# Chunk 9's evictions ahead of the next tile's split, and the attention row normalisation behind h in chunks 7 and 9

**Profile.** The page is one execution under the profiler, slowest core; times in us unless marked ns, Lnnn a source line. Parts: engine busy times, 40 slices in busy tenths (PEclk is TensorE's granted clock), DMA queues, the critical chain, the costliest instruction groups (busy, mean ns, idle before and its releaser), DMA issues.

```text
span 1959.3 us, 22663 instructions
## 1 busy us (share of the span) xinstructions
PE 1737.0 (89%) x7616; PEld 1364.0 (70%) x7616; DVE 1225.0 (63%) x1916; ACT 668.7 (34%) x1195; POOL 756.2 (39%) x870
## 2 busy tenths in 40 slices
PE   6873989989898898989889798998989998989897
PEld 2332867767686776768777686776768777868686
DVE  4656574847648575674847657484765757575744
ACT  3442433242233423323242343324224333333332
POOL 2321344343344434334343344433434343334344
PEclk9996999989899998989989899998989999999999
DMA  7412210302121121211202121030212111111110
GB/s 218 138 65 76 76 54 33 113 28 81 49 91 60 38 96 34 86 54 54 98 22 92 38 103 54 33 118 22 89 41 75 54 60 54 54 54 54 55 43 22
DMA packets 78265, 131.32 MB, mean 67 GB/s; under 512 B 15667, under 2 KB 16190, under 8 KB 78150
## 3 DMA queue, kind: packets, MB, share of 16 engines
q1 hardware_dynamic: 78150, 129.88, 20.1%
HBM read 79.51 MB, written 50.34 MB: 66 GB/s over the span
## 4 chain that ended last, share of the span: by engine, by line
PE 56%; DVE 25%; issue 8%; ACT 6%; POOL 2%; SPq 1%; DMA 1%; DVEq 0%; POOLq 0%; ACTq 0%
PE gate_ps L1328 12%; PE up_ps L1328 11%; PE up_ps L1333 6%; PE gate_ps L1333 5%; PE y_ps L1350 5%; DVE y_acc L1035 5%; PE y_ps L1354 5%; DVE two L959 3%; PE bank L1266 3%; DVE ffn_x L1006 3%; DVE chan L933 3%; PE bank L1271 2%; DVE silu_up L1023 2%; PE bank L1296 1%; PE y_ps L1305 1%
## 5 line engine op out<-in xcount | busy, mean ns | idle before, releaser
L543 POOL TENSOR_TENSOR h<-silu_up,h 128x512 fp32r<-128x512 f32 x176 | 234.0, 1330 | 699.4 <-ACT h L710 699.4
L1328 PE MATMUL gate_ps<-ffn_x,gu_w 128*128 128x512 f32 x1408 | 380.1, 415 | 1.7 <-ACT ffn_x L696 1.7
L1035 DVE SCALAR_TENSOR_TENSOR y_acc<-y_ps,dn_scale,y_acc 128x512 f32<-128x512 f32 x480 | 328.8, 740 | 34.5 <-PE y_ps L1354 34.5
L1328 PE MATMUL up_ps<-ffn_x,gu_w 128*128 128x512 f32 x1408 | 347.9, 389 | 0.0
L1328 PEld LDWEIGHTS gate_ps<-ffn_x,gu_w 128*128 128x128 f32 x1408 | 281.8, 203 | 63.1 <-issue 2.1
L710 ACT ACTIVATE h<-silu_up 128x512 fp32r<-128x512 f32 x176 | 111.3, 632 | 561.8 <-DVE silu_up L1023 561.8
L1328 PEld LDWEIGHTS up_ps<-ffn_x,gu_w 128*128 128x128 f32 x1408 | 264.3, 188 | 55.2
L528 POOL TENSOR_TENSOR y_acc<-y_part,y_acc 128x512 f32<-128x512 f32 x160 | 211.1, 1319 | 236.4 <-ACT y_part L726 236.4
L1350 PE MATMUL y_ps<-h,dn_w 128*128 128x512 f32 x704 | 226.8, 437 | 82.9 <-DVE y_acc L1035 80.2
L1014 DVE SCALAR_TENSOR_TENSOR silu_up<-gate_ps,silu_up 128x512 f32<-128x512 f32 x176 | 120.9, 687 | 225.6 <-ACT silu_up L703 225.3
L1350 PEld LDWEIGHTS y_ps<-h,dn_w 128*128 128x128 f32 x704 | 130.8, 198 | 133.1 <-issue 88.9
(11 more groups left out here) (123 smaller groups left out, 2073.7 us busy)
## 6 DMA issues: line engine op xcount, KB each, us to landing
rows<-in_L_attn_u_dram SPq DMA_DIRECT2D x64, 256.0 KB, 5.8
ug_scratch<-ugo SPq DMA_DIRECT2D x64, 256.0 KB, 2.8
chan<-ug_scratch SPq DMA_DIRECT2D x64, 256.0 KB, 4.5
xb<-in_L_attn_u_dram SPq DMA_DIRECT2D x64, 256.0 KB, 3.7
xnew_scratch<-xb SPq DMA_DIRECT2D x64, 256.0 KB, 3.0
xb<-xnew_scratch SPq DMA_DIRECT2D x32, 256.0 KB, 2.6
two<-xnew_scratch SPq DMA_DIRECT2D x32, 256.0 KB, 3.3
out_dram<-xb SPq DMA_DIRECT2D x32, 256.0 KB, 2.0
```

Of the source, the lines that this page charges most:

```text
L543: nc.gpsimd.tensor_tensor(H2[:, q % 2, :], S[:, q % 2, :], H1[:, q % 2, :].bitcast(F32), ALU.subtract).then_inc(S_["h2_ok"], 1)
L1035: nc.vector.scalar_tensor_tensor(out=acc[:, c_, :], in0=yps[c_][:, :], scalar=dscale[:, c_, i:i + 1], in1=acc[:, c_, :], op0=ALU.mult, op1 ...
L1328: nc.tensor.matmul(dst[:, :], w[:, k, col:col + P], X1[:, k, :], start=(k == 0 and w is W1), stop=False)
```

**Starting point.**

- median of 3 runs: 1961.52 us (1961.17 to 1964.54)
- the profiled execution's own time: 1961.03 us
- its span: 1959.3 us
- mean granted TensorE clock: 0.94 of full
- busy: TensorE, VectorE, ScalarE, GpSimd: 1737.0 (89%), 1225.0 (63%), 668.7 (34%), 756.2 (39%) us
- waits of TensorE, by who ended them: `down` (line 1350) for VectorE's y_acc (line 1035): 80.2 us in 32 waits, longest 5.2
- the same: transposes of the second norm (line 1296) for ScalarE's chan (line 687): 50.9 us in 12 waits, longest 4.9
- the chain that ended last: TensorE 56%, VectorE 25%, issue 8%, ScalarE 6%

**Computes.**

```python
h = layernorm(x) * (1 + ca) + sa
g = sigmoid(h @ gate_w.T + gate_b);  u_g = h * g
s = G * cumsum(b * u_g / G)                     # a scan over time, G = cumprod(tanh(a))
x = x + ga * (c * s + d_eff * u_g)              # d_eff = d + low_rank(mean of u_g over time)
h = layernorm(x) * (1 + cb) + sb
gate, up = h @ w_gu.T                           # 1408 columns each, weights dequantised from FP4
y = (silu(gate) * up) @ w_down.T
out = x + gb * y / rms(y)
```

**Patch.** VectorE and ScalarE call `evict` of chunk 9 (NCH - 2) at the end of the step, ahead of `split_x`, instead of at the start of the next step. `norm_rows` of half 0 moves from chunk 9, ahead of `chunk_h`, to the end of chunk 7; half 1 stays at the end of chunk 9. GpSimd's `rstd_a` moves with them: rows 0 and 1 to the end of chunk 7, rows 2 and 3 to the end of chunk 9.

```diff
--- before.py
+++ after.py
@@ -573,24 +573,21 @@
                         add_part(n - 1, NCH - 1)
                     if i >= 3:
                         add_part(n, i - 2)
-                    if with_next and i == 9:
-                        rstd_a(n + TPB + 1, 0)
-                        rstd_a(n + TPB + 1, 1)
                     if i == 1 and n:
                         for s in range(NSUB):
                             final(n - 1, s)
                         for s in range(NSUB):
                             add_out(n - 1, s)
                     chunk_h2(n, i)
-                    if with_next and i == 9:
-                        rstd_a(n + TPB + 1, 2)
-                        rstd_a(n + TPB + 1, 3)
                     if with_a and i in (2, 3):
                         for e in (2 * i - 4, 2 * i - 3):
                             h_sum(n + TPB, e)
                     if with_p:
                         for s in {6: (0, 1), 7: (2,), 8: (3,)}.get(i, ()):
                             rstd_p(n + 1, s)
+                    if with_next and i in (7, 9):
+                        rstd_a(n + TPB + 1, i - 7)
+                        rstd_a(n + TPB + 1, i - 6)
 
             def h_sum(m, e):
 
@@ -823,7 +820,6 @@
                 m, r = n + TPB, n + 1
                 for i in range(NCH):
                     if i == 0 and n:
-                        evict(n - 1, NCH - 2)
                         evict(n - 1, NCH - 1)
                     if i >= 2:
                         evict(n, i - 2)
@@ -849,6 +845,7 @@
                         if i == 9:
                             for c_ in range(DC):
                                 h_evac(r, c_, (j + 1) % TPB)
+                evict(n, NCH - 2)
                 if with_p:
                     for c_ in range(DC):
                         split_x(r, c_, True)
@@ -856,7 +853,6 @@
             last = NB * TPB - 1
             for n in range(NB * TPB):
                 step(n, n % TPB, n + TPB <= last, n + 1 <= last)
-            evict(last, NCH - 2)
             evict(last, NCH - 1)
             final(last)
 
@@ -1184,8 +1179,6 @@
                     if with_p and i == 5:
                         scan(r, 2, (j + 1) % TPB)
                         scan_tail(r, 1)
-                    if with_next and i == 9:
-                        norm_rows(m + 1, 0)
                     chunk_h(n, i)
                     if with_a and i in (2, 3):
                         for e in (2 * i - 4, 2 * i - 3):
@@ -1214,8 +1207,9 @@
                             add_x(r, 3)
                             norm_p(r, 2, after=3)
                             norm_p(r, 3)
-                    if with_next and i == 9:
-                        norm_rows(m + 1, 1)
+                    if with_next and i in (7, 9):
+                        norm_rows(m + 1, (i - 7) // 2)
+                evict(n, NCH - 2)
                 if with_p:
                     for c_ in range(DC):
                         split_x(r, c_)
```

**Effect.** The kernel now needs 6.2% less time.

The changed kernel took 1841.39 us (median of 4 runs, 1839.15 to 1843.08) against 1962.51 us for the kernel before (4 runs, 1961.17 to 1964.54): a ratio of 0.9381, 95% interval 0.9365 to 0.9398, so 121 us less. The forecast was 1830 us.

A forecast was written before the change was run, and what follows sets the result against it. TensorE was taken to set the end, losing time at boundaries and in chunk 9's normalisation. The sum was 1961.5 - 105 (evictions) - 28 (normalisation) = 1828 us, predicted as 1830 us, between 1795 and 1870.

The forecast's parts named there:

- The prediction's first step: At 15 boundaries, chunk 9's evictions go ahead of VectorE's second split: about 7 us each, 105 us.
- That the normalisation's move would give little: With VectorE nearly full in chunk 7, TensorE loses 1.5 to 2 us in chunk 8, about 2 in 9.
- That this move was worth 28 us: Ending chunk 9's 4.51 us wait and slow matmuls, less new losses: 2 to 3 us net, 11 times, 28 us.
- The clock: Matmuls slowed behind waits: some 2 us of each boundary's gain, and most of the normalisation's 28 us.
- The way by which the time might have ended on the other side: Gate projection waits for delayed splits as `down` does now, chunks 7-9 net lose 1.5 us: about 1978 us, chance 0.03.

**Why the prediction was right, and 11 us too low.**

The main cause of the 121 us is the place of VectorE's evictions of chunk 9. Before, they stood behind the second split of the next tile, which takes VectorE 4.22 us; `down` of chunk 10 needs the accumulators' banks empty, and so TensorE waited 5.2 us at each of 15 boundaries. With the evictions moved alone the kernel took 1863.19 us against 1963.19: 100 us, 83% of the gain of the whole change. With VectorE's three evictions moved and ScalarE's fourth left where it was, 94 us of that was there already. Of the 11 us by which the forecast was too low, about 5 belong to the evictions and 6 to the normalisation.

- The prediction's first step, that the evictions could start as soon as chunk 9's `down` had filled the banks, so that chunk 10's `down` followed at once and the split moved out of TensorE's way: right, at 105 us forecast and 100 measured. TensorE's wait at the boundary fell from 5.16 to 0.26 us. The next gate projection was to end 7.6 us after chunk 9's `down` began, and with the evictions moved alone it ended 7.7 us after, at all 15 boundaries. What was too high is the time of before: the forecast took one boundary, of a step with a normalisation, for all 15. The 11 of that kind took 14.8 us in the mean and gained 7.1, but the four others took 13.9 and gained only 6.2, since TensorE was back at or near full clock there when the next step began. That makes 103 us; where the last 3 us to the measured 100 went is not shown.
- That the normalisation's move would give little, since VectorE is nearly full in chunks 7 to 9: right in the outcome. Chunk 9 got 4.07 us shorter and chunk 8 3.31 us longer, where losses of 1.5 to 2 us in chunk 8 and 2 us in chunk 9 were forecast. That VectorE has no room there is in part argued. With chunk 6's evictions put ahead of the normalisation the wait of 1.7 us passed from the evictions to the product of gate and sigmoid, and the kernel took 1841.83 us, the same. But VectorE is not busy all that time: of the 5.5 us for which the first half of the normalisation holds it in the step read, it waits 1.9 us for GpSimd's reciprocal roots (1.00 and 0.93 us). An order that fills these idle times was not tried.
- That this move was worth 28 us: the term that was mis-sized. Alone it gave 27.8 us (1935.44 us), but on top of the evictions only 21.8 (1863.19 to 1841.39). The prediction added two gains that overlap. By chunk: alone, the move shortens the start of the next step by 0.57 us (from 8.94 to 8.37 us); with the evictions in place, where that stretch has no wait and no lowered clock left, it lengthens it by 0.38 (8.04 to 8.42). VectorE comes to the boundary later: in the steps looked at it starts the last product 0.62 us after chunk 9's `down` begins instead of 0.20, and the split takes 4.69 us instead of 3.21, so that the last gate matmul waits for it. In chunk 10 the overlap is the other way: the move gives 1.50 us with the evictions and 1.10 without. The net of 0.55 us, 11 times, is about the 6 us.
- The clock. The prediction put some 2 us of each boundary's gain to it, and most of the normalisation's. With the order of before, and the two waits filled with matmuls whose results are overwritten, the time fell by 43.6 us to 1919.60, so up to 36% of the gain is the clock (the changed kernel still loses a little of it, at a mean of 0.97 against 0.98 with the waits filled) and the rest is the waits. From the start of chunk 9's `down` to the end of the next gate projection the filled waits saved 1.8 us at the 11 boundaries behind a normalisation and 1.2 us at the four others, where some 2 us were forecast: 24 us in all. The other 20 us or so lie behind chunk 9's wait, which fits a normalisation gain that is mostly clock. In the traces the clock was at its half level behind each wait: eight matmuls took 3.11 us after the 5.16 us wait and 3.76 us after the 4.51 us one, 1.98 us otherwise, and the granted clock was 0.77 over the stretch with the first and 0.73 over the one behind the second; in the changed kernel it is 1.00 over both.

The Trainium skill, "TensorE: Matmul & The Clock Gate", section "HAM oscillation — how this bites in real kernels", tells of a matmul kernel whose TensorE falls to half rate at each wait for data and pays for it behind the wait; the run with the filled waits agrees, with its 43.6 us.

The way by which the time might have ended on the other side, that the delayed split would hold the gate projection as long as `down` had waited, did happen in kind: at six of the 15 boundaries, and with some 0.4 us each, not 5.

**What to carry to other kernels.**

In an in-order engine's program, look for work that a later stage alone needs (a split for the next tile) standing ahead of work that the bottleneck engine needs now (emptying its banks), and price a swap by the wait that it ends plus the slow matmuls behind that wait. Work moved out of a wait into an engine without slack only moves the wait: count the slack of the chunks that receive it, and where two moves both mend one stretch, price the second with the first in place. A price read at one instance of a repeated stage holds for its kind: here four of 15 boundaries were of another kind and gained 6.2 us instead of 7.1.

**What the runs showed of the hardware.**

An operation of VectorE on SBUF can last well over twice as long while GpSimd works: normalising a row tile takes 0.55 us by itself and took 1.48 us beside GpSimd's sum. The two engines' rows in the changed kernel, in order of time (POOL is GpSimd, DVE VectorE):

```profile
909.11 0.55 DVE L886 TENSOR_SCALAR rows<-rows,mvA,rsA 128x512 f32<-128x512 f32 x1 [1.00 <-POOL rsA L505]
...
910.61 1.26 POOL L528 TENSOR_TENSOR y_acc<-y_part,y_acc 128x512 f32<-128x512 f32 x1
...
910.68 1.48 DVE L886 TENSOR_SCALAR rows<-rows,mvA,rsA 128x512 f32<-128x512 f32 x1 [0.93 <-POOL rsA L505]
```

The slow one begins 0.07 us after GpSimd's sum and ends 0.29 us behind it. The splits show the same spread (0.68 us in the median, 1.79 at most), and so four of them took 3.21, 4.22 or 4.69 us in kernels that differ only in order. The Trainium skill, "GPSIMD Engine Reference", section "8. Key points", says that GpSimd shares its SBUF interfaces with VectorE and contends with operations of two SBUF inputs or in a two-port mode; the traces agree in time, and no run here took GpSimd's work away to prove it.
